# A two-layer attention and expert kernel: banks of the first attention shared three in turn, its input loaded transposed, its division moved to the middle stage

## Chip, cores and metric

The kernel runs on one core of a Trainium2 chip. The metric is device time in microseconds, the median of the runs of one kernel. Engines are called by the profile's names: PE (TensorE), DVE (VectorE), ACT (ScalarE), POOL (GpSimd), and SP (SyncE), which here only issues DMAs.

## The reference

The input is x of 8 batch rows x 512 tokens x 256 features, float32. Four blocks follow one another, each with a residual sum and a layer norm:

```python
x = layernorm(x + L0_attn(x))   # 16 heads of 16, softmax with a distance penalty (alibi)
x = layernorm(x + L0_ffn(x))    # base matrix + shared and 6 routed low-rank experts, top 2
x = layernorm(x + L1_attn(x))   # linear attention, elu(q)+1, elu(k)+1
x = layernorm(x + L1_ffn(x))    # shared expert + 8 routed experts, top 2, gelu
```

The change touches the first attention and its hand-over to the second stage:

```python
qkv = (x @ Wqkv + bqkv).reshape(B, L, 3, 16, 16)
scores = einsum('bqhd,bkhd->bhqk', q, k) / 4 - slope[h] * abs(i - j)
out = einsum('bhqk,bkhd->bqhd', softmax(scores), v).reshape(B, L, 256)
return out @ Wout + bout
```

## The kernel before

Three stages follow one another, with a barrier between: the attention (`attention_phase`, to about 645 us), the middle stage (`middle_phase`, 650 to 985 us: output projection, first expert block, linear attention and routing), and the expert stage.

**Attention.** The work goes by batch row (8), in it by quad (4 quads of 4 heads), in it by unit (8 units: key tile kt = u // 2, query half f = u % 2). For each quad a softmax maximum is first bounded from an estimate: `maxima` (line 391) issues one matmul of 48 x 128 x 512 per head side e and unit into one of the two banks of `ps_mx`, and `row_max` (line 537) reduces it on DVE (line 544). This runs two quads ahead of the scores. One small transpose (job "mt") and a copy (`negated`, line 530) turn the maxima of a quad into a row, which SP loads into row 12 of the stack `qs` (`mrow_load`, line 211). `scores` (line 363) then takes four matmuls per unit, and on the diagonal units (0, 2, 5 and 7 of a quad) eight more, into `ps_sc`; ACT takes the exponential of 128 x 1024 (line 491); `pv` (line 350) multiplies with the values into the one bank `ps_o`, two units behind: after unit 1 for the last key tile of the quad before, after units 3, 5 and 7 for the own ones. ACT copies `ps_o` to `oT` after unit 2 (`o_copy`, line 470), and the pv after unit 3 waits for that.

All other uses of PE are jobs of the table `JOBS` (line 44), done after a unit and all through the single bank `ps_job`: "xt" transposes the input (line 326) and ACT copies it twice (lines 460 and 461), "qk" is one of four query/key projections in split precision (lines 331 to 335), "v" one of two value projections (line 339), "mt" as above, and "ot" transposes `oT` back (line 347), after which DVE takes the reciprocal of the sums (line 522) and multiplies (line 528) into `ys`, which POOL stores to DRAM. A job waits until the previous job's bank has been emptied. POOL splits the projections into a high and a low part (`split`, line 277).

**SP's queue** is an order written out by hand. Each batch row issues, for each quad, the mask row (`mrow_load`, 2 DMAs), 4 loads of the maxima stack and 12 loads of the score stack of the next batch row (line 192; they wait for the splits of POOL and for the scores of the quad whose place they take), and once the input load. At the start, all 64 stack loads of row 0 go out before the first mask row; the first score waits for that one. Before anything, DVE and PE wait for five loads at once (`weights_in`, 80). DVE then makes `km` and `qm` (lines 557 and 559) and the near-diagonal tables (lines 565 to 573), and only then takes the first maxima.

**Middle stage.** One iteration works on four batch rows at once, in roles A (output projection), B, C and D. PE's order is transposes of x2, x1 and y (line 898), the projections of C, and later the output projection of A (line 909). SP loads y and x for the next row (`load`, line 827); POOL adds the biases (line 873); ACT copies the transposed y (line 1036). The stage begins with the loads of y, x, `w_out` and `b_out`, for which every engine waits.

## Time and profile before

| | us |
|---|---|
| median of 3 runs (1482.98 to 1485.71) | 1483.18 |
| profiled execution, its own time | 1486.47 |
| its span, first to last instruction | 1484.6 |
| PE busy | 1271.6 (86%) |
| DVE busy | 799.3 (54%) |
| ACT busy | 578.6 (39%) |
| POOL busy | 296.8 (20%) |

A line of the timeline reads: start, duration, engine and line, operation, what is written from what, count, and in brackets how long the engine had been idle and what released it. PE's records overlap: a matmul's time runs from its start to its modelled end, and the next starts before it. A line by stretch reads: the stretch, its length, the busy time and number of instructions of PE, PEld (weight loads), DVE, ACT and POOL, the granted clock of PE as a share of 2.4 GHz, the share of DMA time and GB/s.

### The profile page before, as it was taken

How to read it: one execution, taken by the hardware profiler on the slowest of the kernel's cores; microseconds unless marked ns; L12 is line 12 of the kernel's file. 1: busy time of each engine (PE TensorE's matmuls, PEld its weight loads, DVE VectorE, ACT ScalarE, POOL GpSimd, SP SyncE). 2: the span in 40 equal slices, each digit the busy share in tenths (PEclk: the TensorE clock that was granted, in tenths of full speed). 3: DMA queues.
4: the chain of work that ended last, by engine and by line, in shares of the span. 5: the costliest groups of instructions: out<-in, count | busy, mean ns of one | idle time of the engine just before them, and what ended most of it. 6: DMA issues, size and time to landing. Idle time of an engine off the chain costs nothing. (4 is left out here: it accounts for less than half of the span.)

```text
span 1484.6 us, 25452 instructions
## 1 busy us (share of the span) xinstructions
PE 1271.6 (86%) x7732; PEld 878.9 (59%) x7733; DVE 799.3 (54%) x1905; ACT 578.6 (39%) x897; POOL 296.8 (20%) x270
## 2 busy tenths in 40 slices
PE   3588989888988888845999999868589999999895
PEld 2255555555555555524888888645366666666563
DVE  3757575656565656506777778643222222222477
ACT  1055555555555555631333322212223333333353
POOL 3020202020202020014111111017720000000375
PEclk9589999999999999976999999979889999999998
DMA  5413242333232323147022100027411212121364
GB/s 109 113 29 101 76 104 71 101 79 101 72 101 78 101 71 102 55 133 284 30 58 68 43 14 15 15 89 268 141 56 61 67 60 67 60 67 60 95 181 138
DMA packets 90845, 131.38 MB, mean 88 GB/s; under 512 B 15984, under 2 KB 64864, under 8 KB 90224
## 3 DMA queue, kind: packets, MB, share of 16 engines
q1 hardware_dynamic: 80304, 89.84, 21.9%
q0 software_dynamic: 10496, 40.97, 8.3%
q8 instruction: 25, 0.41, 0.1%
q14 instruction: 20, 0.16, 0.0%
HBM read 57.09 MB, written 39.85 MB: 65 GB/s over the span
## 5 line engine op out<-in xcount | busy, mean ns | idle before, releaser
L544 DVE TENSOR_REDUCE mx<-ps_mx 128x1 f32<-128x512 f32 x512 | 338.6, 685 | 136.8 <-PE ps_mx L398 134.8
L491 ACT ACTIVATE probs<-ps_sc 128x1024 f32<-128x1024 f32 x256 | 259.0, 1026 | 253.8 <-PE ps_sc L386 171.3
L398 PE MATMUL ps_mx<-km,qm 48*128 48x512 f32 x512 | 242.3, 499 | 43.6 <-DVE mx L544 40.2
L1572 PE MATMUL ps_up<-expert_w,xT 128*128 (+1 forms) x416 | 202.3, 610 | 12.8 <-ACT xT L1628 12.8
L1588 PE MATMUL ps_y<-expert_w,hT 128*128 (+1 forms) x832 | 202.4, 387 | 4.0 <-ACT hT L1640 4.0
L374 PE MATMUL ps_sc<-qs,ks 64*128 64x256 f32 x1024 | 184.6, 311 | 5.5 <-DMA qs<-mneg 5.5
L398 PEld LDWEIGHTS ps_mx<-km,qm 48*128 48x128 f32 x512 | 99.1, 195 | 148.0 <-DVE mx L544 119.5
L1588 PEld LDWEIGHTS ps_y<-expert_w,hT 128*128 128x128 f32 x832 | 153.9, 195 | 22.4 <-ACT hT L1640 4.5
L1724 DVE TENSOR_TENSOR pre<-ps_up,b 128x512 f32<-128x512 f32 x104 | 71.8, 691 | 149.4 <-PE ps_up L1572 146.8
L358 PE MATMUL ps_o<-probs,v 128*32 128x512 f32 x1024 | 139.2, 615 | 13.9 <-ACT oT L475 13.5
L374 PEld LDWEIGHTS ps_sc<-qs,ks 64*128 64x128 f32 x1024 | 122.5, 191 | 13.7 <-DMA qs<-mneg 6.0
L1640 ACT COPY hT<-ps_h 128x512 f32<-128x512 f32 x104 | 60.9, 585 | 176.4 <-PE ps_h L1580 176.4
L1553 POOL DMA_INDIRECT got<-routed_scratch,slot x64 | 62.6, 979 | 325.6 <-DMA routed_scratch<-yrow 305.6
L1572 PEld LDWEIGHTS ps_up<-expert_w,xT 128*128 128x128 f32 x416 | 72.8, 195 | 66.8 <-issue 51.7
L275 POOL TENSOR_TENSOR xlo<-xT,xhi 128x512 fp32r<-128x512 f32 x16 | 20.7, 1294 | 323.4 <-ACT xT L461 323.4
L1628 ACT COPY xT<-ps_x 128x256 f32<-128x256 f32 x104 | 38.6, 371 | 113.9 <-PE ps_x L1564 113.2
L381 PE MATMUL ps_sc<-near_hi,pick_half 64*128 64x256 f32 x512 | 79.7, 284 | 0.0
L1564 PEld LDWEIGHTS ps_x<-ident,xrow 128*128 128x128 f32 x208 | 29.9, 145 | 82.0 <-issue 55.1
L1731 DVE TENSOR_TENSOR yrow<-ps_y,b 128x256 f32<-128x256 f32 x72 | 30.6, 424 | 87.9 <-PE ps_y L1588 87.9
L386 PE MATMUL ps_sc<-near_lo,pick_half 64*128 64x128 f32 x512 | 71.0, 251 | 0.0
L1540 POOL DMA_INDIRECT slots_scratch<-x_all,slot x64 | 62.4, 975 | 30.5 <-issue 18.6
L1634 ACT ACTIVATE hid<-pre 128x512 f32<-128x512 f32 x104 | 65.7, 632 | 6.0 <-DVE pre L1724 6.0
(224 smaller groups left out, 1882.0 us busy)
## 6 DMA issues: line engine op xcount, KB each, us to landing
slots_scratch<-zeros POOLq DMA_DIRECT2D x8, 1152.0 KB, 6.9
xrow<-slots_scratch SPq DMA_DIRECT2D x72, 128.0 KB, 2.0
routed_scratch<-yrow SPq DMA_DIRECT2D x72, 128.0 KB, 1.7
qs<-qkhi SPq DMA_DIRECT2D x128, 64.0 KB, 2.2
ks<-qkhi SPq DMA_DIRECT2D x128, 64.0 KB, 2.2
expert_w<-in_rw_dram POOLq DMA_DIRECT2D x2, 4096.0 KB, 19.5
xin<-in_x_dram SPq DMA_DIRECT2D x8, 512.0 KB, 3.6
qm<-qkhi SPq DMA_DIRECT2D x64, 64.0 KB, 2.3
```

Source lines behind the costliest of these rows:

```text
L358: m = pe.matmul(ps_o[VW * j:VW * j + VW, :].rearrange("p (f c) -> p f c", f=2), v[:, kt, QUAD * q + j, :], probs[:, kt, :, HALF * j:HALF * ...
L374: m = pe.matmul(bank[e][:, jj, :], ks[side(e):side(e) + 64, 2 * q + jj, P * kt:P * kt + P], qs[side(e):side(e) + 64, 2 * q + jj, HALF * f: ...
L381: pe.matmul(bank[e][:, :, cols], pick_half[side(e):side(e) + 64, half, :], near_hi[side(e):side(e) + 64, q, kt // 2, half, :, :], start=Fa ...
L386: m = pe.matmul(bank[e][:, 1, cols], pick_half[side(e):side(e) + 64, half, :], near_lo[side(e):side(e) + 64, q, kt // 2, half, :], start=F ...
L398: pe.matmul(ps_mx[:, e, :], qm[side(e):side(e) + SUB + HD, 2 * q + jj, P * qt:P * qt + P], km[side(e):side(e) + SUB + HD, 2 * q + jj, :], ...
L491: act.activation(probs[:, kt, f, :], ps_sc[:, 2 * f:2 * f + 2, :].rearrange("p a b -> p (a b)"), ACT.Exp).then_inc(exp_done, 1)
L544: dve.tensor_reduce(mx[:, q % 2, c:c + 1], ps_mx[:, e, :], AX.X, ALU.max, negate=True).then_inc(mx_done, 1)
L1553: pool.indirect_dma_start(got[:, t, k, :], None, y_dram, bass.IndirectOffsetOnAxis(ap=slot[:, k, i:i + 1], axis=0)).then_inc(gathered[t], 16)
L1572: m = pe.matmul(ps_up[:, par, :], xT[:, k, :], w1[:, e, k, :], start=k == 0, stop=k == KC - 1)
L1588: m = pe.matmul(ps_y[:, par, 0:D], hT[:, c, :], w2[:, e, c, :], start=c == 0, stop=c == FC - 1)
L1634: act.activation(hid[:, :], pre[:, :], ACT.Gelu).then_inc(gelu_done, 1)
L1724: dve.tensor_tensor(pre[:, :].rearrange("p (o f) -> p o f", o=1), ps_up[:, par:par + 1, :], b1[:, e, :], ALU.add).then_inc(up_free, 1)
```

## The change

The host passes the input a second time, transposed, as `xT` of 8 x 128 x 2 x 512; the kernel loads that straight into `xT`. The job kinds "xt" and "ot" go, and with them PE's transposes of the input and of the attention output, four copies of ACT per batch row (two casts `x_high` take their place, after unit 5 of quad 0) and DVE's reciprocal and multiply per quad. The first query/key projection of a row moves from unit 6 to unit 7 of quad 0, the second from there to unit 0 of quad 1.

The two banks of `ps_mx` and the one of `ps_job` become three banks `ps_ring`, used in turn by maxima and jobs alike in the order of PE's program; each use waits for the emptying of the use three before it.

`oT` is stored undivided, with its row of sums, once per quad (`o_store`, on SP). SP gathers the 16 rows of sums of a batch row in the next batch row, behind the stack loads in the iteration q = 1 (`den_load`); DVE takes their reciprocals after its maxima of unit 5 of quad 1 (`reciprocals`), and SP stores them. The last row's sums are handled in the middle stage. There, SP loads the undivided output and the reciprocals (each repeated over its 16 features) in four DMAs, and POOL multiplies them into `yT` (128 x 1024); the transposes of y and ACT's copies go.

At the start the loads are reordered, DVE waits for the projection weights alone, `v` is cleared by POOL and not by DVE, `km` and `qm` are made quad by quad, SP's stack loads go quad by quad, and the near tables are cast by ACT and their low part is made by POOL. In the middle stage `q_exp` is replaced by `q_neg` in place.

The core of the diff:

```diff
-    (0, 1): [("v", 1)], (0, 2): [("mt", 0)], (0, 3): [("xt", 0)], (0, 4): [("xt", 1)],
-    (0, 5): [("ot", 0)], (0, 6): [("qk", 0)], (0, 7): [("qk", 1)],
-    (1, 2): [("mt", 0)], (1, 4): [("qk", 2)], (1, 5): [("ot", 0)], (1, 7): [("qk", 3)],
-    (2, 2): [("mt", 0)], (2, 3): [("v", 0)], (2, 5): [("ot", 0)],
-    (3, 2): [("mt", 0)], (3, 5): [("ot", 0)],
+    (0, 1): [("v", 1)], (0, 2): [("mt", 0)], (0, 7): [("qk", 0)],
+    (1, 0): [("qk", 1)], (1, 2): [("mt", 0)], (1, 4): [("qk", 2)], (1, 7): [("qk", 3)],
+    (2, 2): [("mt", 0)], (2, 3): [("v", 0)],
+    (3, 2): [("mt", 0)],
 }
-
-
-def attention_phase(nc, ctx, block_ctx, a, ident, y_dram, slots_dram, zero_done):
+X_SPLIT = (0, 5)
+RECIP = (1, 5)
+RING = 3
+ROW = [(qd, u, kind, arg) for qd in range(NQ) for u in range(UNITS)
+       for kind, arg in [("max", 0), ("max", 1)] + JOBS.get((qd, u), [])]
+START = ([(0, 0, "qk", w) for w in range(4)] + [(0, u, "max", e) for u in range(UNITS) for e in range(2)] + [(0, 0, "v", 0)]
+         + [(1, u, "max", e) for u in range(2) for e in range(2)] + [(0, 0, "mt", 0)]
+         + [(1, u, "max", e) for u in range(2, UNITS) for e in range(2)])
...
+    ps_ring = ctx.enter_context(nc.psum_tensor("ps_ring", [P, RING, L], F32))
...
+    def row_bank_is_empty(eng, b, qd, u, kind, arg, last):
+
+        n = ROW.index((qd, u, kind, arg))
+        used = [m for m in range(n) if m % RING == n % RING and present(ROW[m], last)]
+        if used:
+            eng.wait_ge(*emptied_in_row(ROW[used[-1]], b))
+        elif isinstance(b, int) and b == 0:
+            eng.wait_ge(*emptied_in_start(START[len(START) - RING + n]))
+        else:
+            before = [m for m in range(len(ROW)) if m % RING == n % RING]
+            eng.wait_ge(*emptied_in_row(ROW[before[-1]], b - 1))
...
+            sp.dma_start(xT[:, :, :], a["xT"][b]).then_inc(x_in, 16)
+
+        def o_store(t):
+            sp.wait_ge(o_copied, t + 1)
+            sp.dma_start(o_dram[bass.ds(t, 1), :, :], oT[:, :]).then_inc(o_out, 16)
+
+        def den_load(b):
+            sp.wait_ge(o_out, 16 * NQ * (b + 1))
+            dens = o_dram.rearrange("(b q) (j r) c -> b (q j) r c", q=NQ, r=VW)[b]
+            sp.dma_start(den[:, :], dens[:, HD, :].rearrange("h (s c) -> h s c", s=P // H)).then_inc(den_in, 16)
+
+        def rec_store(b):
+            sp.wait_ge(rec_done, b + 1)
+            sp.dma_start(rec_dram[b].rearrange("h (s c) -> (h s) c", s=P // H), rec[:, :]).then_inc(rec_out, 16)
 
         x_load(0)
-        sp.dma_start(ident[:, :], a["ident"]).then_inc(weights_in, 16)
-        sp.dma_start(w_stage, a["wqk"]).then_inc(weights_in, 16)
-        sp.dma_start(bqk[:, :], a["bqk"]).then_inc(weights_in, 16)
+        sp.dma_start(w_stage, a["wqk"]).then_inc(wqk_in, 16)
+        sp.dma_start(bqk[:, :], a["bqk"]).then_inc(wqk_in, 16)
         sp.dma_start(mrows[:, :, :], a["mrows"]).then_inc(mrows_in, 16)
         sp.dma_start(slope[:, :], a["slope"]).then_inc(mrows_in, 16)
-        sp.dma_start(wv[:, :, :], a["wv"]).then_inc(weights_in, 16)
-        sp.dma_start(bv[:, :], a["bv"].to_broadcast((P, D))).then_inc(weights_in, 16)
+        sp.dma_start(near_base[:, :, :, :], a["near_base"]).then_inc(near_in, 16)
         sp.dma_start(pick_stage, a["pick_half"]).then_inc(near_in, 16)
-        sp.dma_start(near_base[:, :, :, :], a["near_base"]).then_inc(near_in, 16)
-        sp.wait_ge(mrows_done, 2)
-        for q in range(2):
-            max_stack_loads(0, q, True)
-        for q in range(2):
-            stack_loads(0, q, True)
-        sp.wait_ge(full["xt"], 2)
-        x_load(1)
-        for q in range(2, NQ):
+        sp.dma_start(wv[:, :, :], a["wv"]).then_inc(v_in, 16)
+        sp.dma_start(bv[:, :], a["bv"].to_broadcast((P, D))).then_inc(v_in, 16)
+        sp.dma_start(ident[:, :], a["ident"]).then_inc(v_in, 16)
+        for q in range(NQ):
+            sp.wait_ge(mrows_done, 2 * (q + 1))
             max_stack_loads(0, q, True)
             stack_loads(0, q, True)
         sp.wait_ge(rows_in, 64)
         mrow_load(0, 0)
 
-        def row(b, last):
+        def row(b, first, last):
+            if not last:
+                sp.wait_ge(full["v"], 2 * b + 2)
+                x_load(b + 1)
+            if not first:
+                o_store(NQ * b - 1)
             for q in range(1, NQ):
                 mrow_load(q, NQ * b + q)
                 if not last:
                     max_stack_loads(b + 1, q - 1, False)
                     stack_loads(b + 1, q - 1, False)
+                if not first and q == 1:
+                    den_load(b - 1)
+                if not first and q == 2:
+                    rec_store(b - 1)
+                if not first and q == 3:
+                    sp.wait_ge(rec_out, 16 * b)
+                o_store(NQ * b + q - 1)
             if not last:
                 mrow_load(0, NQ * b + 4)
                 max_stack_loads(b + 1, 3, False)
                 stack_loads(b + 1, 3, False)
 
-        row(0, False)
+        row(0, True, False)
         with sp.Fori(1, B - 1) as b:
-            sp.wait_ge(full["xt"], 2 * b + 2)
-            x_load(b + 1)
-            row(b, False)
-        row(B - 1, True)
+            row(b, False, False)
+        row(B - 1, False, True)
+        o_store(NQ * B - 1)
+        sp.wait_ge(o_out, 16 * NQ * B)
...
+        pool.memset(v[:, :, :, :], 1.0).then_inc(cleared, 1)
...
+        def near_low():
+            pool.wait_ge(near_done, 1)
+            pool.tensor_tensor(near_lo[:, :, :, :, :].rearrange("p q k h c -> p q (k h) c"),
+                               near_stage[:, :, 1].rearrange("p q k h c -> p q (k h) c"),
+                               near_hi[:, :, :, :, 1, :].rearrange("p q k h c -> p q (k h) c").bitcast(F32), ALU.subtract).then_inc(near_done, 1)
+
         x_low(0)
         for w in range(4):
             split(0, w, True)
+        near_low()
         x_low(1)
...
-                for i in range(KT):
-                    m = pe.transpose(ps_job[:, P * i:P * i + P], oT[:, P * i:P * i + P], ident[:, :])
...
-            if not (first and q == 0 and i == 0):
-                pe.wait_ge(mx_done, 2 * unit(b, q, i) + e - 1)
...
+        def x_high(b):
+
+            act.wait_ge(x_in, 16 * (b + 1))
+            for k in range(KC):
+                act.copy(xhi[:, k, :], xT[:, k, :]).then_inc(xhi_done, 1)
...
-                act.wait_ge(full["ot"], t)
+                act.wait_ge(o_out, 16 * t)
...
+        act.wait_ge(near_full, 2)
+        for jj in range(2):
+            m = act.copy(near_hi[:, :, :, :, jj, :].rearrange("p q k h c -> p q (k h) c"),
+                         near_stage[:, :, jj].rearrange("p q k h c -> p q (k h) c"))
+        m.then_inc(near_done, 1)
...
+                    if (q, u) == X_SPLIT and not last:
+                        x_high(b + 1)
...
+        def reciprocals(b):
+            dve.wait_ge(den_in, 16 * b)
+            dve.reciprocal(rec[:, :], den[:, :]).then_inc(rec_done, 1)
...
-        dve.memset(v[:, :, :, :], 1.0).then_inc(cleared, 1)
-        dve.wait_ge(weights_in, 80)
...
+        dve.wait_ge(wqk_in, 32)
...
+                    if (q, u) == RECIP and not first:
+                        reciprocals(b)
...
-            sp.dma_start(y_in_sb[:, :, :], y_dram[b].rearrange("(i p) d -> p i d", p=P)).then_inc(y_in, 16)
+            heads = o_dram.rearrange("(b c q) (j r) t -> b c (q j) r t", b=B, c=KC, r=VW)[b]
+            inverse = rec_dram.rearrange("b (c h) (o t) -> b c h o t", c=KC, o=1)[b]
+            for c in range(KC):
+                sp.dma_start(oraw[:, c, :], heads[c][:, 0:HD, :]).then_inc(o_in, 16)
+                sp.dma_start(scale[:, c, :], inverse[c].to_broadcast((H // KC, HD, L))).then_inc(o_in, 16)
...
+        dens = o_dram.rearrange("(b q) (j r) c -> b (q j) r c", q=NQ, r=VW)[B - 1]
+        sp.dma_start(den[:, :], dens[:, HD, :].rearrange("h (s c) -> h s c", s=P // H)).then_inc(den_moved, 16)
...
-                sp.wait_ge(full["yT"], 2 * i + 2)
-                sp.sem_inc(y_is_free, 1)
+                sp.wait_ge(yT_done, i + 1)
+                sp.sem_inc(o_is_free, 1)
                 sp.wait_ge(xb_done["A"], i + 1)
                 load(i + 1)
+            if isinstance(i, int) and i == 2:
+                sp.wait_ge(rec_done, 1)
+                sp.dma_start(rec_dram[B - 1].rearrange("h (s c) -> (h s) c", s=P // H), rec[:, :]).then_inc(den_moved, 16)
+                sp.wait_ge(den_moved, 32)
...
+                pool.wait_ge(o_in, 32 * KC * (i + 1))
+                if not (isinstance(i, int) and i == 0):
+                    pool.wait_ge(full["out"], 2 * i)
+                pool.tensor_tensor(yT[:, :, :], oraw[:, :, :], scale[:, :, :], ALU.mult).then_inc(yT_done, 1)
...
-                transposes("yT", y_in_sb, i)
...
-                pe.wait_ge(free["yT"], 2 * i + 2)
+                pe.wait_ge(yT_done, i + 1)
...
-                evacuate("yT", lambda b, k: yT[:, k, :], i)
...
+                dve.wait_ge(den_moved, 16)
+                dve.reciprocal(rec[:, :], den[:, :]).then_inc(rec_done, 1)
```

## Rows read from the trace of the kernel before

**Rows 1.** Busy time by stretch: first batch row, rows 1 to 6, last row with handover.
```profile
77.50:148.20 70.70, 64.83 (x521) 40.79 (x519) 45.97 (x77) 38.13 (x43) 11.12 (x11) 0.95 0.27 68
148.20:589.60 441.40, 395.20 (x3192) 241.03 (x3192) 278.82 (x468) 231.92 (x264) 70.94 (x72) 0.97 0.34 88
589.60:650.50 60.90, 47.27 (x450) 26.99 (x449) 24.82 (x46) 34.05 (x37) 2.56 (x3) 0.98 0.16 49
```

**Rows 2.** Timeline of ACT, 219 to 320 us: first exponentials of successive quads.
```profile
221.41 1.94 ACT L491 ACTIVATE probs<-ps_sc 128x1024 f32<-128x1024 f32 x2 [1.20 <-PE ps_sc L386]
...
246.36 1.94 ACT L491 ACTIVATE probs<-ps_sc 128x1024 f32<-128x1024 f32 x2 [0.48 <-PE ps_sc L386]
...
281.19 1.94 ACT L491 ACTIVATE probs<-ps_sc 128x1024 f32<-128x1024 f32 x2 [1.20 <-PE ps_sc L386]
...
296.11 1.94 ACT L491 ACTIVATE probs<-ps_sc 128x1024 f32<-128x1024 f32 x2 [1.20 <-PE ps_sc L386]
...
318.34 1.94 ACT L491 ACTIVATE probs<-ps_sc 128x1024 f32<-128x1024 f32 x2 [0.48 <-PE ps_sc L386]
```

**Rows 3.** Timeline of PE, 231 to 287 us.
```profile
231.13 1.05 PE L326 MATMUL ps_job<-ident,xin 128*128 128x128 f32 x4 [1.63 <-DMA xin<-in_x_dram]
...
243.49 0.50 PE L331 MATMUL ps_job<-xhi,wqk_hi 128*128 128x512 f32 x1
...
252.41 0.49 PE L398 MATMUL ps_mx<-km,qm 48*128 48x512 f32 x1
...
253.09 0.50 PE L331 MATMUL ps_job<-xhi,wqk_hi 128*128 128x512 f32 x1
...
254.68 0.49 PE L398 MATMUL ps_mx<-km,qm 48*128 48x512 f32 x1
...
255.81 1.06 PE L358 MATMUL ps_o<-probs,v 128*32 128x512 f32 x8
256.81 0.66 PE L347 MATMUL ps_job<-ident,oT 128*128 128x128 f32 x4
...
258.96 0.50 PE L398 MATMUL ps_mx<-km,qm 48*128 48x512 f32 x1 [0.82 <-DVE mx L544]
...
270.05 2.05 PE L339 MATMUL ps_job<-wv,xT 128*128 128x128 f32 x16
...
283.32 0.49 PE L398 MATMUL ps_mx<-km,qm 48*128 48x512 f32 x1
...
286.23 1.07 PE L358 MATMUL ps_o<-probs,v 128*32 128x512 f32 x8 [0.43 <-ACT oT L475]
```

**Rows 4.** Timeline of DVE, from 285 us: a run of reductions.
```profile
287.76 2.68 DVE L544 TENSOR_REDUCE mx<-ps_mx 128x1 f32<-128x512 f32 x4 [1.13 <-PE ps_mx L398]
```

**Rows 5.** Timeline of SP's DMA issues: first stack load of a quad, next mask row.
```profile
246.71 0.62 SPq L192 DMA_DIRECT2D qm<-qkhi  x1
...
257.12 1.40 SPq L215 DMA_DIRECT2D qs<-mneg  x2
```

**Rows 6.** Busy time in the stretch of half clock (columns as in rows 1).
```profile
231.20:238.10 6.90, 6.89 (x36) 4.20 (x36) 2.67 (x4) 4.19 (x6) 2.54 (x2) 0.51 0.00 0
```

**Rows 7.** Timelines of the start: first projection, first stack load, first score.
```profile
23.20 0.80 PE L331 MATMUL ps_job<-xhi,wqk_hi 128*128 128x512 f32 x1 [1.16 <-ACT xT L461]
...
30.45 0.72 SPq L192 DMA_DIRECT2D qm<-qkhi  x1
...
75.91 0.80 PE L374 MATMUL ps_sc<-qs,ks 64*128 64x256 f32 x4 [5.53 <-DMA qs<-mneg]
```

**Rows 8.** DMA issues: count, KB each, median us from issue to landing.
```profile
qs<-qkhi SPq DMA_DIRECT2D x128, 64.0 KB, 2.2
...
probs<-in_wqk_dram SPq DMA_DIRECT2D x1, 512.0 KB, 13.7
```

**Rows 9.** Middle stage: timeline of PE, and instructions of line 873 (min/median/max ns).
```profile
771.80 1.04 PE L898 MATMUL ps_mid<-ident,y_in_sb 128*128 128x128 f32 x8
...
L873 POOL TENSOR_TENSOR xb_B<-x_A,b_base x8: 2403/2413/4850, 673.2 to 903.5; 128x1024 f32<-128x1024 f32 x8
```

322 lines of the change are left out of this document (136 added, 186 removed), and 2 rows, old and new, of the table FILLS.

## The prediction

> **What bounds the kernel now.** I read the windows by stage first, then the waits, then one quad of the steady rows instruction by instruction. Six batch rows of the attention take 441.4 us, 73.6 us each; the first takes 70.7 us and the last, with the handover, 60.9 us [rows 1]. TensorE looks busy for 395 of the 441 us, but matmul records overlap, so I price it by start-to-start times instead. The quads (starts of their first exponential) last 24.95 us for quad 0 when TensorE's clock is halved in it, 22.2 us when it is not, 34.8 us for quads 1 and 2 together and 14.9 us for quad 3 [rows 2].
>
> The prices of TensorE's pieces [rows 3]: a unit off the diagonal with its two maxima 0.68 us (252.41 to 253.09); a unit on it 1.13 (254.68 to 255.81); a value product (pv) 1.00 (255.81 to 256.81); the four output transposes at most 0.66 (256.81), say 0.6; a query/key projection 1.59 (253.09 to 254.68); a value projection 2.05. After the output transposes TensorE waits another 0.82 us for a maximum, because VectorE's reciprocal and multiply stand in front of it. Units 2 and 3 have a floor of another kind: 2.91 us from unit 2 to the next pv (283.32 to 286.23), which ends in a wait for ScalarE's copy of the previous output. Nothing in the change shortens that one.
>
> A quad without projections is then 1.13 + 0.68 + 1.00 (units 0, 1, pv) + 2.91 + 1.00 (2, 3, pv) + 0.68 + 1.13 + 1.00 (4, 5, pv) + 0.68 + 1.13 + 1.00 (6, 7, pv) = 12.3 us. Measured: 14.9. The 2.6 us between are the transposes (0.6), the wait behind them (0.8) and some 1.2 us of short waits for one of only two maxima banks. VectorE is close behind: 16 reductions of 0.67 us are 10.7 us and a small copy comes on top [rows 4]. So TensorE and VectorE are held together by the two banks, and neither is full.
>
> **The change part by part.**
> *Ring of three banks and output transposes gone.* With three banks a maximum waits for the reduction three fills back. Laying VectorE's 0.67 us reductions beside the slots above, I find no wait that pv does not already cover, so the quad becomes 12.3 us. The bound on the other side: the ring gives nothing and only transposes and their wait go, 13.5 us.
> *Projections.* Value projections stay in quads 0 and 2; quad 0 keeps one query/key projection, quad 1 has three. Input transposes and their wait for the load (1.63 us, [rows 3]) go. Quads: 12.3 + 2.05 + 1.59 = 16.0; 12.3 + 3 x 1.59 = 17.1; 12.3 + 2.05 = 14.4; 12.3. Sum 59.8 us for 73.6.
> *Input load.* It is now issued behind the previous row's last stack loads, some 8 us into the row, and must land before ScalarE's cast at unit 5 of quad 0, 11 us in; a 512 KB load takes about as long, so I cost it at nothing, and 1 us per row if it lands late. The cast replaces four PSUM copies of ScalarE by two.
> *The new wait.* VectorE takes the reciprocals behind unit 5 of quad 1. Their load stands on SP's queue behind the 16 stack loads of quad 0 of the next row. Those start 3.22 us after the second projection's start (243.49 to 246.71) and take 10.4 us (to 257.12) [rows 3, 5]. That projection now starts 1.13 us into quad 1, so the load is issued at 1.13 + 3.22 + 10.4 = 14.8 us, and lands 2.2 us later, the landing time of a stack load [rows 8], at 17.0. The reciprocal of 128 x 64 lies between nothing and the 0.67 us of a 512-wide reduction; I take 0.4. VectorE is there at 12.7 us (unit 5's second maximum at 11.5, then 1.2). Everything behind it on VectorE waits: the maxima of units 6 and 7. TensorE fills the three free banks and stands from 14.3 us, where it wants the second maximum of unit 7, to 17.4 + 0.67 = 18.1: **3.7 us per row**. Both ends: 0 (the load is somehow earlier) and 5. The next late thing, the row of negated maxima for quad 2, issued behind that load and an output store, would land near 18.5 us and is hidden by the stall; in the first row, without reciprocals, it costs about 0.9 us.
> *The clock.* Now it falls to half (0.51) for 6.9 us after TensorE has stood for the input load [rows 6]; that costs 24.95 - 22.23 = 2.7 us [rows 2]. That idle goes, but 3.7 us of idle in quad 1 is longer than the 1.6 us that preceded the present fall. I take one such fall per row: 2.7 us. Ends 0 and 3.4 (half of 6.9).
> Rows 1 to 6: 59.8 + 3.7 + 2.7 = 66.2 for 73.6, **-44.4 us** for the six. First row: 59.8 + 0.9 + 3 (it starts at the lower clock) = 63.7 for 70.7, -7.0. Last row: two quads with maxima at -2.6, two without at -0.6, and an end without transposes, reciprocal, multiply and POOL's issue, -2.5 by estimate: -8.9.
> *SP's queue.* Added per row: four output stores, a load and a store, six issues of about 0.6 us; removed, nothing. The output stores are waited for by the next copy of ScalarE; by the same addition they are issued 6 us or more before that, against 2.2 us to land: nothing.
> *Start.* The first score waits for the mask row at the end of SP's chain: from 30.45 to 75.91 us, 45.5 us of issues [rows 7], which stay, bar one (-0.6). What moves is its start, set by the second projection. The projections start at 23.20 [rows 7]. The weights (issued 2 us in, landing 13.7 us later, [rows 8]) need 2.4 us of casts, so with unchanged landing the projections start at 18.1: -5. If they land at once, behind the input alone, the chain is next held by the mask rows near 19 us: -11. POOL's large loads now start 2 us later behind a memset, so I take the middle, -8.5 with the issue saved. VectorE's near-diagonal work and POOL's and ScalarE's share of it end before 40 us and lie beside this chain.
> *Middle stage.* Per batch row eight transposes go, at most 1.04 us [rows 9]; the query projection behind them then waits 0.3 us for its split. POOL's multiply, as wide as its 2.4 us addition [rows 9], runs while TensorE does other rows. At the very start it is on the path, in place of transposes and copies that take about as long, and three extra issues of some 0.5 us delay the first weights by 1.5 us. One addition took 4.85 us beside VectorE's casts [rows 9]; should the second multiply do so, 2.5 us are lost. Net -4, ends -6 and +2.
> By the Trainium skill (SBUF — State Buffer, Who interferes with whom), VectorE and GpSimd share a port pair, and one can block the other for a whole instruction; if the second multiply meets this, the middle is -1.5 instead of -4.
>
> Sum: -44.4 - 7.0 - 8.9 - 8.5 - 4 = -72.8. The profiled execution took 1486.5 us, 3.3 above the median 1483.2; against the median the forecast is **1410 us**.
>
> **The rivals.**
> *A, no stall and no clock fall:* the six rows save 13.8 each, 83 in all: 1372 at the extreme; with either of the two partly present, 1390. For it: only SP's order delays the load, and TensorE's slack is thin. Against: 14.8 against 12.7 us.
> *B, the ring gives little:* 13.5 us per quad, 1.2 us more in 30 quads: 1445. For it: ScalarE's copy already ends one wait per quad. Against: the summed slots.
> *C, slower than before:* a ring of banks makes TensorE stop briefly all through the row, so that its clock keeps falling. Place: every quad; price 2.7 us per fall of 6.9 us. The gain without any fall is 72.8 + 16 = 89 us, so it decides from 33 falls, half of the rows' time at 1.2 GHz; at 36 falls the time is 1491. Against: between its falls the clock stays full although the present ring of two has short waits in every quad (0.97 over six rows, [rows 1]).
> The Trainium skill (TensorE: Matmul & The Clock Gate, A second HAM failure mode: psum-queue depth-cycling) describes exactly such an oscillation from cycling through PSUM banks; by that rule 1491, by the trace 1410.
> *D, the weights land as late as now and the input lands late each row:* +3.5 + 7: 1420.
>
> **How the numbers follow.** Forecast 0.45 (with D inside it), A 0.25, B 0.24, C 0.02, something else of either sign 0.04. The range 1384 to 1442 leaves out the extreme of A and of B and all of C. A measurement of this kernel can tell about 0.2% (3 us) from no change; every case but C lies beyond it. Faster 0.96, same 0.01, slower 0.03.
>
> **What would show it.** VectorE idle in front of the reciprocal with the load as its releaser, about 4.5 us in each of six rows, and a TensorE gap of 3 to 4 us before a maximum in quad 1, followed by about 7 us of half clock; quad 3 at 12.3 us (13.5 means B); the first score near 67 us; rows of about 66 us; a middle stage shorter by a few us. Wrong, if rows stay over 71 us, if quad 1 shows no gap, or if the clock is low over many stretches outside quad 1.

## The result, and the profile after

The kernel after the change takes 1433.37 us (median of 4 runs, 1429.45 to 1440.96), the kernel before, on the same chip, 1483.08 (4 runs). The ratio is 0.9672, with a 95% interval from 0.9628 to 0.9717: faster by some 50 us, where 73 were forecast. The profiled execution took 1440.96 us, with a span of 1439.2; the span before was 1484.6, so the two traces to be compared are 45.4 us apart. (The profiled execution after is the slowest of its four; the medians are 49.7 us apart.)

First the windows by stage. The columns are those of [rows 1]; the second stretch is the first batch row, the third rows 1 to 6, the fourth the last row with the handover, the fifth the opening of the middle stage.

```profile
0.00:65.33 65.33, 33.54 (x88) 20.30 (x91) 38.59 (x61) 8.86 (x9) 19.97 (x21) 0.67 0.63 118
65.33:130.67 65.34, 62.30 (x504) 39.35 (x504) 42.58 (x70) 36.67 (x41) 11.13 (x11) 0.91 0.35 93
130.67:525.48 394.81, 357.05 (x3052) 218.47 (x3049) 258.09 (x426) 222.52 (x253) 67.26 (x67) 0.96 0.41 110
525.48:576.25 50.77, 43.79 (x429) 24.45 (x427) 21.42 (x37) 33.69 (x37) 0.00 (x0) 0.99 0.16 47
576.25:644.90 68.65, 18.72 (x72) 15.17 (x72) 14.81 (x52) 3.69 (x8) 17.68 (x16) 0.61 0.74 241
```

The whole difference is in this table. The middle stage is read from its first instruction to the start of VectorE's last residual addition `res_C` (at 970.46 us before, 925.13 after).

| part | before | after | difference | forecast |
|---|---|---|---|---|
| to the first exponential | 77.5 | 65.3 | -12.2 | -8.5 |
| first row | 70.7 | 65.3 | -5.4 | -7.0 |
| rows 1 to 6 | 441.4 | 394.8 | -46.6 | -44.4 |
| last row and handover | 60.9 | 50.8 | -10.1 | -8.9 |
| middle stage | 320.0 | 348.9 | **+28.9** | **-4** |
| the rest | 514.1 | 514.1 | 0 | 0 |
| span | 1484.6 | 1439.2 | -45.4 | -72.8 |

The attention did a little better than forecast, and the middle stage gave 29 us of it back.

**One row of attention.** ScalarE's timeline, first exponentials of the quads of row 5 (answers to [rows 2]); the line of L483 between them is the rounding of the next input.

```profile
395.55 1.94 ACT L517 ACTIVATE probs<-ps_sc 128x1024 f32<-128x1024 f32 x2 [1.24 <-PE ps_sc L419]
...
406.05 1.14 ACT L483 CAST xhi<-xT 128x512 fp32r<-128x512 f32 x2 [0.30 <-DMA xT<-in_xT_dram]
...
411.26 1.03 ACT L517 ACTIVATE probs<-ps_sc 128x1024 f32<-128x1024 f32 x1 [0.41 <-PE ps_sc L419]
...
434.15 1.94 ACT L517 ACTIVATE probs<-ps_sc 128x1024 f32<-128x1024 f32 x2 [0.49 <-PE ps_sc L419]
...
448.53 1.94 ACT L517 ACTIVATE probs<-ps_sc 128x1024 f32<-128x1024 f32 x2 [1.25 <-PE ps_sc L419]
...
460.53 1.02 ACT L517 ACTIVATE probs<-ps_sc 128x1024 f32<-128x1024 f32 x1 [1.26 <-PE ps_sc L419]
```

The quads last 15.7, 22.9, 14.4 and 12.0 us. The input's load is only just in time: ScalarE waited 0.30 us for it.

**The wait on the sums in quad 1.** SP's issue of their load, VectorE's reciprocals, TensorE's gap, and the granted clock behind it (windows):

```profile
425.02 0.62 SPq L250 DMA_DIRECT2D den<-o_scratch  x1
```
```profile
427.15 0.55 DVE L548 RECIPROCAL rec<-den 128x64 f32<-128x64 f32 x1 [4.66 <-DMA den<-o_scratch]
```
```profile
428.30 0.50 PE L429 MATMUL ps_ring<-km,qm 48*128 48x512 f32 x1 [3.99 <-DVE mx L563]
```
```profile
428.70:432.10 3.40, 3.40 (x13) 1.42 (x13) 1.33 (x3) 0.00 (x0) 0.00 (x0) 0.50 0.37 86
```

The load was issued 13.8 us into quad 1 and landed some 2 us later; VectorE stood 4.66 us in front of it, and TensorE 3.99 us once its three banks were full. Then the clock stood at half of 2.4 GHz for 3.4 us. All six rows show this: VectorE's idle adds up to 29.6 us, TensorE's gaps are 3.98 to 5.27 us, and the half clock behind them lasts 6.8 us in three rows and 3.4 in the other three.

**The start.** First projection, first stack load on SP, first score (answers to [rows 7]), and the projection weights' load (to [rows 8]):

```profile
9.54 0.80 PE L368 MATMUL ps_ring<-xhi,wqk_hi 128*128 128x512 f32 x1 [9.54 <-DVE wqk_lo L572]
```
```profile
17.12 0.72 SPq L214 DMA_DIRECT2D qm<-qkhi  x1
```
```profile
63.75 0.58 PE L407 MATMUL ps_sc<-qs,ks 64*128 64x256 f32 x2 [12.34 <-DMA qs<-mneg]
```
```profile
probs<-in_wqk_dram SPq DMA_DIRECT2D x1, 512.0 KB, 4.1
```

The weights landed 4.1 us after their issue, not 13.7, and the first projection came 13.7 us earlier. The stack loads moved up by 13.3 us, which covers the whole gain of 12.2.

**The middle stage.** POOL's timeline from the first product on, with SP's issues for the second batch and TensorE's two gaps:

```profile
589.75 2.33 POOL L911 TENSOR_TENSOR yT<-oraw,scale 128x1024 f32<-128x1024 f32 x1 [12.38 <-DMA b_out<-in_b_out_dram]
592.04 2.33 POOL L901 TENSOR_TENSOR xb_A<-x_in_sb,b_out 128x1024 f32<-128x1024 f32 x1
...
596.20 1.08 POOL L906 DMA_DIRECT2D expert_w<-in_sw_dram  x2
597.27 1.05 POOL L906 DMA_DIRECT2D expert_w<-in_rw_dram  x2
629.21 2.33 POOL L911 TENSOR_TENSOR yT<-oraw,scale 128x1024 f32<-128x1024 f32 x1 [30.89 <-DMA scale<-rec_scratch]
```
```profile
594.40 0.62 SPq L849 DMA_DIRECT2D oraw<-o_scratch  x1
...
597.39 0.46 SPq L851 DMA_DIRECT2D x_in_sb<-in_x_dram  x1
```
```profile
592.23 5.53 PE L941 MATMUL ps_mid<-w_out,yT 128*128 128x256 f32 x16 [19.10 <-POOL yT L911]
...
631.59 2.93 PE L941 MATMUL ps_mid<-w_out,yT 128*128 128x256 f32 x6 [27.56 <-POOL yT L911]
```

The same stretch on POOL in the kernel before (the middle stage starts at 650.50 there), and SP's issue for the second batch:

```profile
658.91 2.35 POOL L873 TENSOR_TENSOR xb_A<-x_in_sb,b_out 128x1024 f32<-128x1024 f32 x1 [7.29 <-DMA b_out<-in_b_out_dram]
...
667.48 1.08 POOL L878 DMA_DIRECT2D expert_w<-in_sw_dram  x2
668.56 1.05 POOL L878 DMA_DIRECT2D expert_w<-in_rw_dram  x2
669.62 2.35 POOL L873 TENSOR_TENSOR xb_A<-x_in_sb,b_out 128x1024 f32<-128x1024 f32 x1
```
```profile
661.28 0.38 SPq L828 DMA_DIRECT2D y_in_sb<-y_scratch  x1
```

Here is where the 29 us are. SP issues the second batch's loads behind POOL's first addition. That addition started 8.4 us into the stage before; now the product stands ahead of it, started at 13.5, and the addition at 15.8. So the second batch's loads were issued 18.2 us into the stage and not 10.8. POOL's expert loads, 9 MB of weights, moved by only 3 us (from 17.0 to 19.9), since they wait for the stage's other weights. Before, the second batch was issued 6 us ahead of them, about what it takes to land (6.3 us for y); now they are issued within two microseconds of each other, and the second product waits 30.89 us for its reciprocals. The start of `res_A` from the stage's start, batch by batch, was 14.7, 31.0, 68.6, 100.4 and 134.8 us, and is 19.9, 59.2, 99.4, 130.6 and 164.6: 5 us are lost ahead of the first batch, 23 more ahead of the second, and 2 to 3 ahead of the third.

Ahead of the third batch the trace shows a second cost of the product. POOL and VectorE at that time:

```profile
643.21 2.34 POOL L911 TENSOR_TENSOR yT<-oraw,scale 128x1024 f32<-128x1024 f32 x1 [7.01 <-DMA scale<-rec_scratch]
```
```profile
643.43 2.14 DVE L1246 SCALAR_TENSOR_TENSOR gsum_B<-gsum_B 128x4 f32<-128x4 f32 x1
...
645.82 2.07 DVE L1254 TENSOR_TENSOR w_B<-kept_B,gsum_B 128x32 f32<-128x32 f32 x1
```

These two small instructions take 0.17 and 0.19 us elsewhere in the stage. Here the first ends at 645.57, as the product does (645.55), and the second at 647.89, as the addition behind it does (645.50 to 647.84); TensorE, which needs what VectorE makes from them, stands 5.46 us until 648.63. That they waited for POOL is read from these times; no run tests it.

### The profile page after: what moved, and what is told of

It is laid out like the page before. It is cut to its first block and busy times, and to the rows that moved or that the text cites. A ratio compares the mean times of both kernels' runs of the same rounds, so it can differ in the third digit from the quotient of the medians.

```text
span 1439.2 us, 25149 instructions
## 1 busy us (share of the span) xinstructions
PE 1218.0 (85%) x7476; PEld 844.4 (59%) x7477; DVE 773.5 (54%) x1848; ACT 561.8 (39%) x867; POOL 313.1 (22%) x272
## 5 line engine op out<-in xcount | busy, mean ns | idle before, releaser
L563 DVE TENSOR_REDUCE mx<-ps_ring 128x1 f32<-128x512 f32 x512 | 326.0, 682 | 114.8 <-PE ps_ring L429 112.7
L517 ACT ACTIVATE probs<-ps_sc 128x1024 f32<-128x1024 f32 x256 | 254.8, 1025 | 178.2 <-PE ps_sc L419 114.7
L429 PE MATMUL ps_ring<-km,qm 48*128 48x512 f32 x512 | 216.6, 487 | 38.5 <-DVE mx L563 26.8
L429 PEld LDWEIGHTS ps_ring<-km,qm 48*128 48x128 f32 x512 | 97.0, 194 | 147.8 <-DVE mx L563 80.6
L407 PE MATMUL ps_sc<-qs,ks 64*128 64x256 f32 x1024 | 166.2, 302 | 14.2 <-DMA qs<-mneg 14.2
L1618 PEld LDWEIGHTS ps_y<-expert_w,hT 128*128 128x128 f32 x832 | 153.6, 195 | 21.5 <-ACT hT L1670 3.8
L391 PE MATMUL ps_o<-probs,v 128*32 128x512 f32 x1024 | 142.4, 628 | 13.6 <-ACT oT L497 13.4
L407 PEld LDWEIGHTS ps_sc<-qs,ks 64*128 64x128 f32 x1024 | 117.4, 189 | 24.0 <-DMA qs<-mneg 15.3
L1670 ACT COPY hT<-ps_h 128x512 f32<-128x512 f32 x104 | 60.9, 586 | 176.2 <-PE ps_h L1610 176.2
L941 PE MATMUL ps_mid<-w_out,yT 128*128 128x256 f32 x128 | 33.6, 422 | 46.7 <-POOL yT L911 46.7
L1570 POOL DMA_INDIRECT slots_scratch<-x_all,slot x64 | 62.5, 977 | 30.5 <-issue 19.2
```

What stands on the lines that cost most here:

```text
L391: m = pe.matmul(ps_o[VW * j:VW * j + VW, :].rearrange("p (f c) -> p f c", f=2), v[:, kt, QUAD * q + j, :], probs[:, kt, :, HALF * j:HALF * ...
L407: m = pe.matmul(bank[e][:, jj, :], ks[side(e):side(e) + 64, 2 * q + jj, P * kt:P * kt + P], qs[side(e):side(e) + 64, 2 * q + jj, HALF * f: ...
L429: pe.matmul(ps_ring[:, bank, :], qm[side(e):side(e) + SUB + HD, 2 * q + jj, P * qt:P * qt + P], km[side(e):side(e) + SUB + HD, 2 * q + jj, ...
L517: act.activation(probs[:, kt, f, :], ps_sc[:, 2 * f:2 * f + 2, :].rearrange("p a b -> p (a b)"), ACT.Exp).then_inc(exp_done, 1)
L563: dve.tensor_reduce(mx[:, q % 2, c:c + 1], ps_ring[:, bank, :], AX.X, ALU.max, negate=True).then_inc(mx_done, 1)
L1570: pool.indirect_dma_start(slots_dram, bass.IndirectOffsetOnAxis(ap=slot[:, k, i:i + 1], axis=0), x3[:, i, :], None).then_inc(scattered, 16)
```

## The experiments

All ratios are against the kernel before, run beside it on the same chip.

| kernel | median us | ratio (95%) | first exp. | rows 1 to 6 | middle |
|---|---|---|---|---|---|
| after | 1433.4 | 0.967 (0.963-0.972) | 65.3 | 394.8 | 348.9 |
| expert loads late | 1421.1 | 0.956 (0.952-0.960) | 63.7 | 398.2 | 327.4 |
| sums' load early | 1427.3 | 0.959 (0.955-0.964) | 64.7 | 389.9 | 343.9 |
| both | 1414.8 | 0.950 (0.946-0.954) | 64.1 | 395.0 | 331.3 |
| banks split | 1481.3 | 0.997 (0.995-1.000) | 63.7 | 436.4 | 338.5 |
| both, input ahead | **1396.1** | **0.942 (0.938-0.945)** | 63.1 | 376.1 | 324.0 |
| the same, weights first | 1397.5 | 0.941 (0.938-0.943) | 63.1 | 375.5 | 328.1 |
| both, banks split | 1431.8 | 0.963 (0.957-0.968) | 64.6 | 404.0 | 333.5 |
| before, loads meet | 1498.1 | 1.009 (1.006-1.011) | 79.9 | 441.5 | 329.9 |
| old order of loads | 1449.3 | 0.974 (0.970-0.979) | 75.5 | 401.9 | 341.2 |
| input ahead, clearing late | 1396.3 | 0.938 (0.932-0.944) | 64.9 | 370.0 | 334.3 |
| rows' loads first | 1439.8 | 0.970 (0.965-0.976) | 66.0 | 399.4 | 342.9 |

The last three columns are of the one profiled execution each. The middle stage of kernels that are alike in it differs by 10 us between executions (324.0 and 334.3), so there only a large difference says anything. Means say more. The five kernels with the middle stage of the change (after, sums' load early, banks split, old order, rows' loads first) take 338.5 to 348.9 us in it, 343 on average; the five in which nothing but the expert loads moved there take 324.0 to 334.3, 330 on average. The four with the rows of the change (after, expert loads late, old order, rows' loads first) take 394.8 to 401.9 us for rows 1 to 6, 399 on average. So the trace of the kernel after has the longest middle stage and the shortest rows of its kind, and the loss of 28.9 us is nearer 23 as a rule. The first exponential scatters too: 63.1 to 65.3 us where the start is that of the change, 77.5 and 79.9 where it is that of before.

**Expert loads one iteration later.** My theory of the middle stage: two sets of loads meet. Edit, in POOL's body:

```diff
-            if isinstance(i, int) and i == 1:
-                for dst, src, s in loads_behind:
-                    pool.dma_start(dst, src).then_inc(s, 16)
...
+            if isinstance(i, int) and i == 2:
+                for dst, src, s in loads_behind:
+                    pool.dma_start(dst, src).then_inc(s, 16)
```

> The changed kernel, with POOL's six loads of expert weights and tables (9.5 MB) issued in the third iteration of the middle stage, behind its addition, and not at the start of the second. Theory: in the changed kernel the second row's output and reciprocals (issued 594 to 598 us) meet these loads (595 to 598 us) and land 31 us later, where PE waits 27.6 us. Then here the loads land in 6 to 10 us, the wait is at most 5 us, and the kernel takes about 1407 us (-26). Rival: the four loads are slow by themselves, because each reciprocal row is read 16 times: then the wait stays over 15 us and the time over 1420.

POOL's timeline of that kernel, whose middle stage starts at 574.83:

```profile
602.45 4.00 POOL L908 TENSOR_TENSOR yT<-oraw,scale 128x1024 f32<-128x1024 f32 x1 [9.82 <-DMA scale<-rec_scratch]
...
624.65 1.08 POOL L913 DMA_DIRECT2D expert_w<-in_sw_dram  x2
```

The second product starts 27.6 us into the stage instead of 53.0, and the stage takes 327.4 us for 348.9: 21.5 of the 28.9 us are back. TensorE waits 2.84 us for it and not 27.56, as expected. But the time is 14 us above the 1407 expected, and above the rival's 1420, though the rival's long wait isn't there. The median fell by 12 us (the ratio from 0.967 to 0.956), the profiled span by 23; part of that difference is that the profiled execution of the kernel after was the slowest of its four and this one the fastest of its own. So the collision is worth 12 to 21 us; the means of five against five say 13. About 5 us of the rest are the opening (first `res_A` at 19.5 us).

The other 2 to 3 us are lost ahead of the fourth batch, at a collision that this edit only moved: SP's loads for the fourth batch now go out from 623.55 us on, the first of them 1.1 us ahead of the expert loads.

```profile
659.13 2.35 POOL L908 TENSOR_TENSOR yT<-oraw,scale 128x1024 f32<-128x1024 f32 x1 [26.38 <-DMA scale<-rec_scratch]
```
```profile
660.87 5.86 DVE L1176 TENSOR_SCALAR x_B<-res_B,mean_var_B,rstd_B 128x256 f32<-128x256 f32 x4 [0.67 <-ACT rstd_B L1077]
```
```profile
666.78 1.09 PE L930 MATMUL ps_mid<-ident,x_B 128*128 128x128 f32 x8 [3.62 <-DVE x_B L1176]
```

The fourth product waits 26.38 us for its reciprocals, as the second did in the kernel after. It costs little here, because TensorE has other batches' work: its stop is 3.62 us, and that is for VectorE, whose four instructions for `x_B` take 5.86 us beside POOL's work where the first four for `x_A` took 1.38.

The second product took 4.00 us here, beside two subtractions of VectorE with both inputs in SBUF, this one and the next at 603.30:

```profile
602.43 0.95 DVE L1278 TENSOR_TENSOR w_qkv_lo<-q_neg,w_qkv_hi 128x768 fp32r<-128x768 f32 x1
```

By the Trainium skill (SBUF — State Buffer, Who interferes with whom) such an instruction contends with a GpSimd one that reads SBUF; this product agrees, and costs 1.7 us once.

**The same collision made in the kernel before.** Edit: there too the expert loads move, into iteration 0 behind POOL's addition, where SP issues the second batch.

> The kernel before the change, with the middle stage's expert loads issued in the first iteration, right behind POOL's addition, at the time at which SP issues the second batch's loads. In the kernel before they were issued 5 us later, when the second batch had landed. Theory: the 9.5 MB of expert weights delay whatever small load is issued together with them, whether there is a product on POOL or not; the second batch lands over 15 us later, and the time rises by 10 to 20 us to some 1495 to 1505 us. Rival: only the loads of the attention output and of the reciprocals, new in the change, are slow beside the expert weights; then this kernel takes as long as the one before (within 3 us).

```profile
665.05 1.05 POOL L881 DMA_DIRECT2D expert_w<-in_rw_dram  x2
693.53 2.33 POOL L873 TENSOR_TENSOR xb_A<-x_in_sb,b_out 128x1024 f32<-128x1024 f32 x1 [27.43 <-DMA x_in_sb<-in_x_dram]
```

With no product anywhere, the plain load of 512 KB now keeps POOL waiting for 27.43 us. The load of y, issued 0.4 us ahead of it, landed in 9.1 us, this one in 30.0. The time rises by 0.9% (13 us), of which the trace shows 10 in the middle stage (320.0 to 329.9) and 2.4 ahead of the first exponential, where nothing was changed. The rival, that only the new kinds of load are slow, falls. The collision costs less than in the kernel after: the second `res_A` starts 12 us later, at 43.1 us, while TensorE still had work of the first batch.

**The sums' load right behind the mask row of quad 1**, ahead of the 16 stack loads:

```diff
                 mrow_load(q, NQ * b + q)
+                if not first and q == 1:
+                    den_load(b - 1)
                 if not last:
                     max_stack_loads(b + 1, q - 1, False)
                     stack_loads(b + 1, q - 1, False)
-                if not first and q == 1:
-                    den_load(b - 1)
```

> The changed kernel, with the load of the sums issued right behind the mask row of quad 1 and ahead of the 16 stack loads. Theory: VectorE's wait of 5 us in front of the reciprocal goes, and with it TensorE's stop of 4 us in quad 1 and the fall of the clock after it; what is left there is the mask row of quad 2, late by about 1 us. Rows 1 to 6 go from 65.8 to 61 or 62 us: -22 us or so, 1411. Rival: the mask row becomes the bound and takes all of it back, or the clock falls anyhow: rows stay over 64 us.

The stall is gone: VectorE never waits for the load, TensorE has no gap over 2.2 us in quad 1 in any row, and quad 1 lasts 17.9 us in most rows instead of 23. But a typical row only fell from 65.0 to 63.8 us, where 61 or 62 were expected, and the time to 1427 and not 1411: quad 0 rose from 15.7 to 17.8 and quads 2 and 3 by 0.8 each. The first is a new wait. SP and ScalarE in row 5 of that kernel, which starts at 385.68:

```profile
394.45 0.35 SPq L241 DMA_DIRECT2D xT<-in_xT_dram  x1
...
399.07 0.66 SPq L250 DMA_DIRECT2D den<-o_scratch  x1
```
```profile
398.21 1.14 ACT L483 CAST xhi<-xT 128x512 fp32r<-128x512 f32 x2 [2.31 <-DMA xT<-in_xT_dram]
```

The input's load is issued 8.8 us into the row and not 6.7, and ScalarE, with the exponentials queued behind its rounding, waits 2.31 us. In row 4 the short waits of TensorE behind that late rounding (1.09 and 0.88 us) were followed by 6.8 us of half clock, and quads 0 and 1 took 18.9 and 19.2 us. The chain closes on itself: input load, projections, splits (20.8 us into the row), 64 stack loads on SP one behind the other, and behind the last of them the next input load, 51.6 us after the first of them; SP is never free for over 0.71 us in between. That loop is now as long as the row.

**Both edits.**

> Both moves of the two runs before. Theory: they add up, since they lie in different stages: about -48 us, 1385. Rival: less than the sum by over 5 us.

The two gains add, but each is smaller than I had put it: 0.950, where 0.967 less 0.011 and 0.008 gives 0.948; the time is 1414.8 us for the 1385 expected.

**The input's load between the two halves of the last stack loads**, with both edits:

```diff
             for e in range(2):
+                if e == 1 and next_x is not None:
+                    sp.wait_ge(full["v"], 2 * next_x)
+                    x_load(next_x)
                 for row, src, w in ((0, qkhi, 0), (1, qklo, 0), (2, qkhi, 0), (0, qkhi, 1), (1, qkhi, 1), (2, qklo, 1)):
```

> The kernel with both edits (expert loads one iteration later, denominators' load right behind the mask row of quad 1), and each row's input load issued between the two halves of the last stack loads of the row before, instead of behind them. With both edits alone a typical row took 63.8 us, its input load was issued 8.7 us after the row's first exponential and ScalarE's rounding of it ran at 12.5 us, where the kernel after the change has 6.7 and 10.4. Theory: with the wait on the denominators gone, SP's queue is what sets the row (the splits at 20.8 us release its stack loads, they run with hardly a gap into the next row, and the next input load stands behind them); with the load issued near 4.5 us the rounding runs near 9 us, quad 0 goes from 17.9 to about 15.8 us, rows 1 to 6 lose some 2 us each, and the time is about 1402 us beside 1414 with both edits. Rival: the row is set by VectorE and TensorE already, quad 0 stays near 17.9 us and the time near 1414 us.

Row 5 of that kernel starts at 373.79:

```profile
378.36 0.35 SPq L244 DMA_DIRECT2D xT<-in_xT_dram  x1
```
```profile
383.93 1.14 ACT L487 CAST xhi<-xT 128x512 fp32r<-128x512 f32 x2
```

The load is issued 4.6 us into the row, the rounding has no wait, quad 0 is 15.7 us again, and rows 2 to 5 take 61.6 us each. The time is 1396.1 us, 6 below the 1402 expected. The loop through SP's queue was the bound, and this kernel is faster than both kernels of the change.

**Weights ahead of the first attention output in the middle stage**, on top: `load(0)` moved behind the first two of `WEIGHTS`.

> The same as the run before it, and in the middle stage the weights of the output projection and its bias are loaded ahead of the first attention output, not behind it. Theory: VectorE and TensorE wait for the first product on POOL, and that for whatever of the six loads lands last, which is the bias (issued 3.8 us into the stage, landed 9 us later); ahead of the five others it lands some 2.5 us sooner, the first product starts about 11 us into the stage instead of 13.4, and the time falls by 2 us. Rival: the landing is set by the amount loaded and not by the order, the attention output then lands last, and the time doesn't move (within 1 us).

```profile
564.52 2.33 POOL L913 TENSOR_TENSOR yT<-oraw,scale 128x1024 f32<-128x1024 f32 x1 [11.20 <-DMA scale<-rec_scratch]
```

The bias landed 3.1 us after its issue instead of 9, and now the reciprocals end the wait. The product started 12.3 us into the stage, barely sooner, and the time didn't move (1397.5). That is the rival's outcome; that the amount loaded sets the landing wasn't tested by loading less.

**Two banks for maxima and one for the rest**, with everything else of the change: what the ring is worth.

```diff
+    def lane(items, n):
+        return items[n][3] if items[n][2] == "max" else 2
...
-        return ROW.index((qd, u, kind, arg)) % RING
+        return lane(ROW, ROW.index((qd, u, kind, arg)))
```

> The changed kernel, with the three banks not shared in turn: the maxima alternate between two as before the change, the jobs have the third. All else is as in the changed kernel. Theory (the ring is worth 1.2 us a quad): quad 3 takes 13.2 us and not 12.0, quads 0 and 2 about 1 us more, quad 1 less since the stop there is set by VectorE (but the stop begins earlier): rows about 69 us, +20 us in all, 1453. Rival: the gain per quad came from the transposes and the wait behind them alone: quad 3 stays within 0.3 us of 12.0.

> Two banks for the maxima and one for projections and transposes, as before the change, with everything else of the change and both edits. With the banks split and neither edit the time was 1481 us, and the quads of a row 17.9, 24, 16.4 and 14.1 us. Theory: the ring is worth what it saves in quads 0, 2 and 3 (2.1, 2.0 and 2.1 us), and the stall in quad 1 is the same 6 us with either; with both edits quad 1 falls to about 18, a row is 66.4 us beside 63.8 with the ring, and the time about 1424 us. Rival: with split banks the stall was part of a chain of its own and quad 1 stays over 21 us; the time is then over 1440 us.

Without the two edits this is as slow as the kernel before (0.997): 436.4 us for rows 1 to 6, with quads of 17.9, 24, 16.4 and 14.1. I had expected 1453 us, with quad 3 at 13.2. With the edits rows 2 to 5 take 66.5 us each (66.4 expected) and the time is 1431.8 us (1424 expected). So the transposes and the division that left the attention were worth little as long as the stall stood there: they save 441.4 - 436.4 = 5 us with it and 37 without. The ring takes another 436.4 - 394.8 = 42 us with the stall (38 against the mean of the four kernels). Without it, it takes 404.0 - 395.0 = 9 us as long as SP's loop binds, and 404.0 - 376.1 = 28 together with the input's load ahead; how those 28 divide isn't known, as no kernel had split banks with that load ahead.

**Old order of the first loads**, VectorE's cast waiting for the value weights as well:

> The kernel after the change with its first loads in the order of before (identity, projection weights, biases, mask rows, slopes, value weights, their bias, pick matrix, base), and VectorE's cast waiting for the projection and value weights, as before. The input still comes transposed and is loaded first. Theory: of the 10.6 us by which the first exponential came earlier, most is due to the order of the loads, since the first projection came 13.7 us earlier and only some 4 us of that are the transposes of the input; with the order undone the cast starts some 7 us later and the first exponential comes near 71 us (65.3 now, 75.9 before), the time is 5 to 6 us up, about 1439 us. Rival: the transposes were the gain, or the start is bound by the key and query rows on POOL's queue and by the stack loads; then the first exponential stays within 2 us of 65.3, and the time at 1433 us.

```profile
20.41 0.69 DVE L567 CAST wqk_hi<-probs 128x1024 fp32r<-128x1024 f32 x1 [20.26 <-DMA bv<-in_bv_dram]
```

The first exponential comes at 75.5 us, where 71 were expected, and 2.0 before that of the kernel before (77.5; the 75.9 in the expectation is its first score). So the order with its earlier wait is worth some 10 of the 12.2 us, more than I expected. The other 2, the missing transposes with the rest of the start's changes, are no more than the scatter. The weights themselves landed in 3.9 us here; the wait was for the bias behind them, 16.1 us.

**Key and query rows' loads first on POOL**, with the filling of `v` behind them:

> The kernel after the change with POOL's filling of the value tile with ones issued behind its four loads of key and query rows, not ahead of them, so that these loads (256 KB each) start some 2 us sooner, as in the kernel before. There the projection weights landed 13.7 us after their issue, in the kernel after 4.1, and in the kernel with the old order of loads 3.9. Theory: the rows' loads are what the weights met in the kernel before; with them early again the weights land over 9 us after their issue, the first projection starts near 15 us instead of 9.5, and the first exponential comes 3 to 5 us later than 65.3. Rival: the weights landed late for the way in which the input was loaded, which is now transposed already and contiguous in each partition; then they land within 6 us here too, and the first exponential stays within 2 us of 65.3 us.

```profile
10.80 0.69 DVE L566 CAST wqk_hi<-probs 128x1024 fp32r<-128x1024 f32 x1 [10.65 <-DMA bqk<-in_bqk_dram]
```

The signs named for the rival came: the weights landed in 4.8 us and the first exponential came at 66.0. But this doesn't show that the way of the input's load was the cause, since here the weights go out just ahead of POOL's loads. In the kernel before they go out just behind the first of them (first fence; this kernel in the second):

```profile
1.42 0.69 POOL L267 DMA_DIRECT2D ks<-in_k_rows_dram  x1 [0.24 <-issue]
1.91 0.43 SPq L223 DMA_DIRECT2D probs<-in_wqk_dram  x1
```
```profile
1.33 0.42 SPq L257 DMA_DIRECT2D probs<-in_wqk_dram  x1
1.42 0.70 POOL L308 DMA_DIRECT2D ks<-in_k_rows_dram  x1 [0.24 <-issue]
```

What does stand behind them here is the small bias, issued 0.46 us after the weights: it took 9.0 us and not 4.0, and the cast started 5 us later. So for the bias the theory holds, and it fits the weights' 13.7 us before; a run with the weights behind and the input transposed would settle it. The first exponential hardly moved, because the chain is next held by the slopes, which landed 14.7 us after their issue.

**Clearing of slots later** in the best kernel:

> The kernel with both edits and the early input load (1396 us), with POOL's last clearing of slots issued only once the scores of the last row's first quad are done, not right behind the one before it. In that kernel rows 2 to 5 took 61.6 us each and row 6 66.4, and in row 6 SP's stack loads took up to 1.7 us each to issue while two clearings of 1.2 MB ran. Theory: the second clearing holds up SP's queue in row 6; without it row 6 falls to 61.6 us and the time by 4 to 5 us, to about 1391. Rival: row 6 is long for the jobs that the last row leaves out or the stack loads themselves; it stays at 66 us and the time at 1396.

SP's issues in row 6 of the kernel without this edit, while POOL's clearings of 1.2 MB run:

```profile
471.10 2.29 SPq L214 DMA_DIRECT2D ks<-qkhi  x2
473.43 1.45 SPq L214 DMA_DIRECT2D ks<-qklo  x1
474.92 1.54 SPq L214 DMA_DIRECT2D qs<-qkhi  x1
476.51 1.62 SPq L214 DMA_DIRECT2D qs<-qklo  x1
```

An issue takes up to 1.6 us instead of 0.59, and later in that row TensorE waits 3.35 us for a mask row; with the edit the wait is 0.50 and row 6 falls from 66.4 to 60.8 us. The theory of the row holds. In the whole time it isn't seen: the medians are equal, the ratios (0.938 and 0.942) overlap, and the profiled middle stage was 10 us longer. Whether those 5 us arrive stays open.

## Why the prediction was right about the sign and wrong about the size

**The step that failed** is the one in "Middle stage": that at the very start the multiply "is on the path, in place of transposes and copies that take about as long, and three extra issues of some 0.5 us delay the first weights by 1.5 us". The stage was put at -4 net, with +2 as the far end; measured +28.9 in this trace, and some 23 on the mean of five. I had followed TensorE's wait for the first product, which is worth 5.2 us, and not who else waits behind it: SP's loads for the second batch wait for the addition that now stands behind the product on POOL. They moved from 10.8 to 18.2 us into the stage, onto the expert weights. Moving those away gave back 21.5 us of the profiled stage (13 on the means), and making the same meeting in the kernel before cost 10 to 13. With this one term set to the 28.9 of the trace the forecast is 1443 us, against 1433 measured. The terms of the attention, too small by 5.5 us together, make up half of that, and the other 4 are that the two traces are 45.4 us apart and the medians 49.7. That 1433 lies within the stated range of 1384 to 1442 is in part luck, for nothing in the range allowed for a loss of this size here. In steady iterations nothing came either: 34.4 us before and 34.3 after. The transposes went, but TensorE then waits 0.32 us for the split; where the rest of their 1.04 us went isn't shown.

**The ring and the transposes**: right in sum. Quads 0, 2 and 3 were put at 16.0, 14.4 and 12.3 us and are 15.7 to 16.5, 14.4 and 12.0. How the gain divides was not right. Of quad 3's 2.6 us I gave 1.4 to the transposes with their wait and 1.2 to the ring (rival B's 13.5). With split banks it takes 14.1: the transposes are worth 0.8 and the ring 2.1. The two errors nearly cancel.

**The new wait**: right in its place, its releaser and its size. VectorE's idle was put at 4.5 us and is 4.9 on average; TensorE's stop at 3.7 and is 4.0 to 5.3. Quad 1 was put at 23.5 us with stall and clock, and is 22.9 to 24.6. What I had wrong is what it is worth to take the wait away. I priced the attention without it at 59.8 us a row, as rival A's extreme did; measured 63.8, then 61.6 with the input's load ahead. Quads 2 and 3 are 0.8 us longer each once nothing stands ahead of them, and SP's loop, with its slack gone, had taken 2 us of quad 0. That the issues added to SP's queue cost nothing was true only beside the stall.

**The clock**: one fall per row was put at 2.7 us. It came in every row, but in three of them the half clock lasted only 3.4 us, which can cost 1.7 at most; the quads with the long fall took 23.7 to 24.6 us, those with the short one 22.9 to 23.0. The term was somewhat too large.

**The input's load**: right. In row 5 it was issued at 6.7 us into the row, not 8, and ScalarE waited 0.30 us (0.16 to 1.09 in rows 1 to 6); 2 us more on SP's queue, and it was late.

**The start** was put at -8.5 with an end at -11, and was -12.2: the term of the weights' landing was too small. First and last row were off by 1.6 and 1.2 us, in opposite directions.

**The rivals.** Rival B gave 1445 us, and 1433 lies between it and the forecast, but its mechanism isn't there: quad 3 takes 12.0 us and not 13.5. Rival C didn't come: the mean clock of rows 1 to 6 is 0.96 (0.97 before), every fall but the first row's stands behind the one gap in quad 1, and with that gap gone it is 0.98 over the same rows, and 0.99 with the input's load ahead. By the Trainium skill (TensorE: Matmul & The Clock Gate, A second HAM failure mode: psum-queue depth-cycling) cycling through PSUM banks can make the clock oscillate; this kernel cycles through three and doesn't show it. The port of VectorE and POOL did no harm to the products in the kernel after: all eight took 2.33 to 2.37 us. The harm seems to be on the other side, which the prediction had not priced: VectorE stood beside the product and the addition, as at 643.43 us above.

What stays open: the middle stage before is known from one trace, so the size of the loss, 29 us in this trace and 23 against the mean, is not sharper than that. With the expert loads late some 10 us of it remain on average, of which 5 are in the opening; the rest isn't taken apart.

## What to carry to other kernels

When work moves to another engine, ask not only who waits for its result but what stands behind it on that engine's queue, and which transfers are released by that; then look at what else is issued at the time they now move to. A large load that met nothing before the change can meet a small one after it. The meeting need not be removed: a batch or two later TensorE has other work while the small load is late, and the same wait of 26 us costs it under 4. And a stall hides the next bound: taking it away first showed a loop through 64 issues of SP that was as long as the row, and moving one load inside that queue was worth as much as the stall itself.
